# Last block without GpSimd's drain, and the last shared results added in the middle of the tables' chain

## The diff under test

The last block is opened with `no_gpsimd_drain=True`, as the three blocks ahead of it are. `tables()` is split in two, and `add_x1` of the last step stands between the halves.

```diff
                     link(V.scalar_tensor_tensor(current[:, :], at_row[:, :], 0.0, passed[:, :], ALU.is_ge,
                                                 ALU.subtract))
+
+                def rows_of_tables():
                     link(V.tensor_tensor(at_row[:, :], at_row[:, :], sign[:, :], ALU.mult))
                     link(V.tensor_tensor(at_row[:, :], at_row[:, :], start[:, :], ALU.add))
                     link(V.tensor_tensor(at_row[:, :], at_row[:, :], back[:, :], ALU.add))
@@
                 v.wait_ge(consts, 11)
                 tables()
                 add_x1(STEPS - 1)
+                rows_of_tables()
                 v.wait_ge(table_rows, 1)
                 V.tensor_copy(c.weights_at[:, 2:2 + CHOICES * SLOT_TILES], ps_table[:, 0:CHOICES * SLOT_TILES])
                 V.tensor_copy(c.rows_at[:, :], ps_table[:, CHOICES * SLOT_TILES:])
@@
-        with nc.Block() as block:
+        with nc.Block(no_gpsimd_drain=True) as block:
```

## The program it belongs to

```python
x = x + jnp.tanh(g_xattn[0]) * xattn(_layernorm(x), ctx_768, Wq, Wk, Wv, Wout, bout)

def ffn(x, Wg, W1, W2, Ws1, Ws2):        # E = 16, K = 2, H = 128
    scores = jax.nn.softmax(xf @ Wg.T, axis=-1)
    wk, idx = jax.lax.top_k(scores, K)
    cw = jnp.sum(jax.nn.one_hot(idx, E) * wk[..., None], axis=1)
    h = _gated_mlp_act(jnp.einsum('td,edh->teh', xf, W1))
    z = jnp.einsum('te,teh,ehd->td', cw, h, W2)
    ys = _gated_mlp_act(xf @ Ws1) @ Ws2
    return z + ys
x = x + jnp.tanh(g_ffn[0]) * ffn(_layernorm(x), Wg, W1, W2, Ws1, Ws2)
```

## Baseline

| | |
|---|---|
| median of 3 runs | 992.02 us (991.86 to 994.16) |
| the profiled execution, its own time | 994.32 us |
| its span | 992.5 us |
| PE busy | 919.1 us, 93% |
| DVE busy | 806.0 us, 81% |
| ACT busy | 524.2 us, 53% |
| POOL busy | 495.0 us, 50% |

### One profiled run, no edit

The page is one execution under the profiler, slowest core; times in us unless marked ns, Lnnn a source line. Parts: engine busy times, 40 slices in busy tenths (PEclk is TensorE's granted clock), DMA queues, the critical chain, the costliest instruction groups (busy, mean ns, idle before and its releaser), DMA issues. The chain is left out here.

```text
span 992.5 us, 20889 instructions
## 1 busy us (share of the span) xinstructions
PE 919.1 (93%) x6722; PEld 854.1 (86%) x6722; DVE 806.0 (81%) x1840; ACT 524.2 (53%) x1191; POOL 495.0 (50%) x604
## 2 busy tenths in 40 slices
PE   6699999999999999999779999998797889899994
PEld 6599999999999999998768888887597889699993
DVE  7899999999999999988568989988476568278773
ACT  6577776777777775644254455553043334144441
POOL 4346354453645355343434555554346457457765
PEclk9799999999999999999779999999999889999997
DMA  8213323332233222221153444443799998478880
GB/s 238 73 47 105 91 61 92 92 105 66 86 92 105 71 68 72 70 71 44 38 192 107 171 168 164 169 161 121 273 317 350 336 353 279 148 256 269 264 279 27
DMA packets 108342, 151.15 MB, mean 152 GB/s; under 512 B 21830, under 2 KB 72394, under 8 KB 108240
## 3 DMA queue, kind: packets, MB, share of 16 engines
q1 hardware_dynamic: 92880, 107.60, 35.0%
q0 software_dynamic: 15360, 42.24, 11.2%
HBM read 90.19 MB, written 65.90 MB: 157 GB/s over the span
## 5 line engine op out<-in xcount | busy, mean ns | idle before, releaser
L671 POOL TENSOR_TENSOR prob<-prob,row_sum 128x616 f32<-128x616 f32 x64 | 77.9, 1217 | 141.9 <-DVE row_sum L893 141.9
L1527 POOL DMA_INDIRECT rows_scratch<-prow x80 | 78.7, 984 | 66.2 <-DVE prow L1666 37.2
L1116 POOL DMA_INDIRECT rows_scratch<-row,slot x64 | 67.9, 1061 | 75.4 <-DVE row L1367 60.7
L1527 POOL DMA_INDIRECT out<-prow x80 | 78.7, 984 | 49.7 <-issue 26.8
L1624 ACT ACTIVATE eyT_hi<-ps_ey 128x512 fp32r<-128x512 f32 x80 | 47.9, 599 | 105.2 <-PE ps_ey L1549 105.2
L75 PE MATMUL ps_h<-w_flat,eyT_hi 128*128 x320 | 97.5, 305 | 0.0
L1649 DVE TENSOR_TENSOR eyT_lo<-ps_ey,eyT_hi 128x512 fp32r<-128x512 f32 x80 | 55.3, 692 | 49.0 <-ACT eyT_hi L1624 46.2
L76 PE MATMUL ps_h<-w_flat,eyT_hi 128*128 x320 | 90.6, 283 | 0.0
L77 PE MATMUL ps_h<-w_flat,eyT_lo 128*128 x320 | 90.5, 283 | 0.0
L75 PE MATMUL ps_s<-M_hi,xT_hi 128*128 128x308 f32 x256 | 82.0, 320 | 7.4 <-PEq L387 4.1
L805 ACT ACTIVATE prob<-prob,rstd 128x616 f32<-128x616 f32 x64 | 51.9, 811 | 67.4 <-DVE prob L883 67.4
(11 more groups left out here) (283 smaller groups left out, 3338.8 us busy)
## 6 DMA issues: line engine op xcount, KB each, us to landing
prow<-rows_scratch SPq DMA_DIRECT2D x160, 258.0 KB, 3.6
rows_scratch<-blank SPq DMA_DIRECT2D x34, 258.0 KB, 3.8
xT_raw<-in_xT SPq DMA_DIRECT2D x32, 256.0 KB, 4.5
x_tok<-in_x SPq DMA_DIRECT2D x32, 256.0 KB, 2.8
x_scratch<-x_tok SPq DMA_DIRECT2D x32, 256.0 KB, 3.1
row<-x_scratch SPq DMA_DIRECT2D x16, 512.0 KB, 3.9
x_ahead<-in_x SPq DMA_DIRECT2D x26, 256.0 KB, 4.4
w_raw<-in_W SPq DMA_DIRECT2D x16, 256.0 KB, 3.5
```

Source lines behind the costliest of these rows:

```text
L671: nc.gpsimd.tensor_tensor(pr, pr, row_sum[i][:, :].unsqueeze(2).broadcast_to((P, H, CK)), ALU.mult).then_inc(normed, 1)
L1116: pool.indirect_dma_start(c.rows1, bass.IndirectOffsetOnAxis(slot1[:, t:t + 1], 0), row[G % NX][:, i, :], None).then_inc(scattered[G % NX] ...
L1527: pool.indirect_dma_start(dram, bass.IndirectOffsetOnAxis(target, 0), row[u][:, i, 0:columns], None, bounds_check=bound, oob_is_err=False) ...
```

## A guess before measuring

The prediction took GpSimd's drain to bound the program's end and TensorE, arriving last behind its fillers, the hand-over. It summed 992.0 - 5.3 + 0.7 = 987.4 us, with 986.0 to 989.0 us as the range.

## Measured

Run time stayed within half a per cent, down by 0.4%.

The kernel took 988.02 us in the median of 20 runs (984.69 to 994.55); the kernel before took 992.38 us in the median of its 20 (989.1 to 996.54). The ratio is 0.996 with a 95% interval of 0.9945 to 0.9975, so 2.5 to 5.5 us less. Single runs scatter by more than the change is worth: the profiled execution of the changed kernel was its slowest, 994.55 us with a span of 992.7 us, as long as the profiled one of before. So the two spans are compared stretch by stretch. Of the 22 runs of the kernel before that were taken beside the experiments, one took 1146.05 us at a mean granted clock of 0.739, where the others had 0.962 to 0.972, and the ratios leave it out.

The account below looks back on a forecast made before the run.

Parts of the forecast that it names:

- these 5.3 us: End of the program: leaving out GpSimd's drain removes its 5.3 us whole, provided nothing after the block takes the same time.
- the strongest way to no gain: Program end waits for the same GpSimd flush, so 5.3 us come back and 0.7 us stay: 992.7 us; no separate chance.
- the hand-over: Fused stage to expert passes: GpSimd arrives some 1.5 us earlier, TensorE becomes last, so it comes about 0.7 us later.

## Afterwards

### Why the prediction was right, and where one term was too small

What made the kernel faster is that GpSimd's drain at the end of the program is gone, and that alone. In the profile of before the drain took 5.299 us, with every other engine done. With only the drain left out the kernel took 986.32 us beside 992.89 us, ratio 0.9943 (0.9922 to 0.9963), 5.7 us less by that ratio; the way from GpSimd's last branch to the end of the span was 0.3 us in place of 5.7 us. The prediction took these 5.3 us off whole, and that was right: the end of the span came 5.4 us sooner.

The prediction named as the strongest way to no gain that what ends the program waits for the same flush of GpSimd, so that the time comes back behind the block. It does not: the execution's own time exceeded the span by 1.82 us with the drain and by 1.85 us without.

The prediction said that the new order would make the hand-over (from the first operation of the tables in the fused stage to the moment at which all engines go on to the passes) longer, not shorter, since TensorE behind its fillers arrives last. That was right. GpSimd left its work 1.4 us earlier (11.2 us behind the first operation of the tables, 12.6 us before), and this bought nothing, as TensorE arrived later, 3.9 us behind GpSimd's branch. With 8 of the 22 fillers taken out of the changed kernel, the hand-over was 2.6 us shorter (12.7 us) and TensorE was still the last.

The size of this term was wrong: 0.7 us were forecast, 2.4 us were measured, 15.3 us in place of 12.9 us, in the profile of the changed kernel and again in that of the new order with the drain kept. The forecast let the fillers take their 7.36 us of before at the clock of before. But the adds in the middle of the chain also lengthen the time for which TensorE stands idle before the tables' matmuls, from 0.93 to 2.07 us, and in all three profiles with that idle time the granted clock then fell to the lower level, 1.2 GHz, 0.50 to 0.54 in the windows, for 3.3 us of the fillers or of the matmuls just before them. In the changed kernel the fillers took 9.05 us. With six more filler matmuls laid into the idle time, the clock stayed at 2.4 GHz, the fillers took 7.36 us, and the hand-over 13.65 us. That is 0.7 us above the 12.92 us of before, what the prediction had worked out at full clock; the other 1.7 us go with the clock. The Trainium skill, TensorE: Matmul & The Clock Gate, in the section on the HAM clock gate (Part 1), says that the clock's gate follows how busy the engine has recently been, and that idleness throttles it. The runs agree: filling the idle time was the only edit between 9.05 and 7.36 us. That edit was profiled once, and the clock also falls in other places of every execution, so the link rests on three profiles with the idle time and a fall and three without either. They do not show that one idle time of this length is enough. Ahead of the last step's sums TensorE had already been idle for 2.24 us in the kernel before, without a fall, and in the three kernels whose clock fell the second idle time of 2.06 to 2.07 us followed 3.1 us of sums behind that one.

The sum then stands at -5.4 + 2.4 = -3.0 us by the profiles, where -4.6 us was forecast. The measured change, 2.5 to 5.5 us less, takes in both, and so does not tell them apart. The two halves timed one by one give 0.9943 x 1.0023 = 0.9966, beside 0.996 for both. The median came out at 988.02 us, forecast 987.4 us. That it is so close, with one of the two terms too small by 1.7 us, is luck within the scatter of the runs (984.69 to 994.55 us). The range of 986.0 to 989.0 us had been argued from the drain alone, whole or not at all, and left this scatter out; with the drain's time not saved, 992.7 us by the same sum, the time would have lain outside it. The time of the new order alone, ratio 1.0023 (0.9996 to 1.005), leaves no room for a gain of more than 0.4 us from it; that it costs time rests on the profiles of the hand-over rather than on that interval.

### What to carry to other kernels

In this kernel the drain of an engine whose transfers had already landed was pure time at the end of the program: look at what stands between the last useful instruction and the end of the span, and check that the time beyond the span does not grow when it goes. Where engines meet, work out for each when it arrives, fillers counted. GpSimd was the last here by only some 0.6 us, so making it 1.4 us earlier could bring 0.6 us at most, and the same move made TensorE the last. When a change lengthens TensorE's idle time, price what follows at both levels of its clock.

### What the runs showed of the hardware

The drain of GpSimd took 5299 ns in each of the two profiles that have it, with no packet of any DMA queue in that time. That the granted clock fell at all behind some 2 us of idle time was not expected: with 0.93 and 0.97 us in that place all 22 fillers ran at 1.00 (7.36 us, in the kernel before and in the one with the drain alone left out), and with 2.06 to 2.07 us the clock was at 0.50 to 0.54 for 3.3 us, in three profiles of three. Three profiles are few, and idle times between these were not tried.
